# Norm roots and FFN routing exponentials as powers on GpSimd, and all norm scaling on VectorE, in a one-core transformer kernel

### What does this kernel compute?

```python
def layernorm(x, w, b):
    mu = jnp.mean(x, axis=-1, keepdims=True)
    var = jnp.mean(jnp.square(x - mu), axis=-1, keepdims=True)
    return (x - mu) * jax.lax.rsqrt(var + EPS) * w + b
...
hn = layernorm(x, ln1_w, ln1_b)
...
x1 = x + attn
hn2 = layernorm(x1, ln2_w, ln2_b).reshape(s * b, h)
logits = hn2 @ router_w.T
rp = jax.nn.softmax(logits, axis=-1)
topw, topi = jax.lax.top_k(rp, K)                       # 8 experts, K = 2
gates = jnp.sum(jax.nn.one_hot(topi, E, dtype=hn2.dtype) * topw[..., None], axis=1)
hmid = jax.nn.gelu(jnp.einsum('th,ehf->tef', hn2, w1), approximate=False)
y = jnp.einsum('tef,efh->th', hmid * gates[:, :, None], w2)
return x1 + y.reshape(s, b, h)
```

### What was edited?

The iteration for the reciprocal root on VectorE is replaced by two GpSimd instructions, an addition of epsilon and a power with exponent -0.5. The exponentials of the FFN's two routings become powers of e on GpSimd. ScalarE no longer scales any group of a norm; VectorE scales all four. The GpSimd stream is reordered for this, and two constant tiles are set up.

```diff
+            def norm_rsqrt(j):
+                pool.wait_ge(dve_st, j + 1)
+                if j:
+                    pool.wait_ge(dve_hn, j)
+                link(pool.tensor_scalar(rstd[:], stat2[:, :, 1], EPS, None, ALU.add))
+                pool.tensor_tensor(rstd[:], rstd[:], minus_half[:], ALU.pow).then_inc(pool_rs, 1)
+
+            def route_exp(c):
+                pool.wait_ge(dve_ld, HALVES + c + 1)
+                if c:
+                    pool.wait_ge(dve_gates, c)
+                pool.tensor_tensor(expo[:], euler[:], rt[:, 0], ALU.pow).then_inc(pool_re, 1)
...
-            for n in range(FB // 4):
+            pool.memset(minus_half[:], -0.5).then_inc(pool_const, 1)
+            pool.memset(euler[:], E_BASE).then_inc(pool_const, 1)
+            pool.wait_ge(pool_const, 5)
+            for n in range(FB // 4 - 1):
                 weight_low(n)
+            norm_rsqrt(0)
+            weight_low(FB // 4 - 1)
             for r in range(RT):
                 spread_values(0, r)
+            norm_rsqrt(1)
             soft_sum(0, 0)
             residual_bias(0)
...
-            for r in range(RT - 1):
-                soft_sum(1, r)
+            soft_sum(1, 0)
+            norm_rsqrt(2)
+            soft_sum(1, 1)
+            soft_sum(1, 2)
+            route_exp(0)
             residual_bias(1)
             residual_in(0)
+            norm_rsqrt(3)
             residual_in(1)
+            route_exp(1)
...
         def _(act):
-            def norm_apply(j):
-                slot, c = j // HALVES, j % HALVES
-                act.wait_ge(dve_rs, j + 1)
-                if c:
-                    act.wait_ge(pe_hT, j)
-                for g in range(GROUPS // 2):
-                    ins = nc.scalar.activation(hn[:, slot, g], (y_tok, x1_tok)[slot][:, c, g], ACT.Identity,
-                                               scale=lnw[:, 1, g:g + 1], bias=lnw[:, 3, g:g + 1])
-                ins.then_inc(act_hn, 1)
...
-            norm_apply(0)
...
-            norm_apply(1)
...
-            norm_apply(2)
...
-            route_exp(2, 1.0)
...
-                if i == 4:
-                    norm_apply(3)
...
-                if i == 12:
-                    route_exp(3, 1.0)
...
         def _(dve):
...
-                dve.wait_ge(act_re, j + 1)
+                dve.wait_ge(*((act_re, j + 1) if j < HALVES else (pool_re, j - HALVES + 1)))
...
                 for g in range(GROUPS):
                     ins = dve.bn_aggr(stat2[:, g], stat6[:, g])
-                link(ins)
...
+                ins.then_inc(dve_st, 1)
 
             def norm_apply(j):
 
                 slot, c = j // HALVES, j % HALVES
                 if c:
                     dve.wait_ge(pe_hT, j)
-                for g in range(GROUPS // 2, GROUPS):
+                dve.wait_ge(pool_rs, j + 1)
+                for g in range(GROUPS):
                     ins = dve.tensor_scalar(hn[:, slot, g], (y_tok, x1_tok)[slot][:, c, g], stat2[:, g, 0:1],
-                                            lnw[:, 1, g:g + 1], ALU.subtract, ALU.mult)
+                                            rstd[:, g:g + 1], ALU.subtract, ALU.mult)
                 ins.then_inc(dve_hn, 1)
```

More of the change, by code:

```diff
@@ L14 @@
+import math
 from contextlib import ExitStack
@@ L20 @@
 F32R = mybir.dt.float32r
-I32 = mybir.dt.int32
 ALU = mybir.AluOpType
@@ L47 @@
 HD = D // HEADS
+E_BASE = math.e
 HG = 4
@@ L52 @@
 MASKED = -1e30
-RSQRT_SEED = 0x5F3759DF
-HALLEY = 3 / 8
 ROW_BQ, ROW_BK, ROW_BV, ROW_LN1W, ROW_LN1B, ROW_LN2W, ROW_LN2B = range(7)
@@ L153, in build @@
         stat2 = sb("stat2", [P, GROUPS, 2])
-        lnw = sb("lnw", [P, 4, GROUPS])
+        rstd = sb("rstd", [P, GROUPS])
+        euler = sb("euler", [P, GROUPS, E])
+        minus_half = sb("minus_half", [P, GROUPS])
         top = sb("top", [P, E // K, GROUPS, E])
@@ L169, in build @@
                              "ld_w1", "ld_w2"))
-        pool_const, pool_chain, pool_yb, pool_vx, pool_xo, pool_w1 = (
-            sem(s) for s in ("pool_const", "pool_chain", "pool_yb", "pool_vx", "pool_xo", "pool_w1"))
+        pool_const, pool_chain, pool_yb, pool_vx, pool_xo, pool_w1, pool_rs, pool_re = (
+            sem(s) for s in ("pool_const", "pool_chain", "pool_yb", "pool_vx", "pool_xo", "pool_w1",
+                             "pool_rs", "pool_re"))
         act_cols, act_x, act_proj, act_g, act_gT, act_y, act_hT, act_qk, act_exp, act_pT = (
@@ L189, in build @@
         act_k, act_hh = sem("act_k"), sem("act_hh")
-        act_v, act_lg, act_hn, pool_sum, dve_sum, dve_mid, dve_rs, pe_lg = (
-            sem(s) for s in ("act_v", "act_lg", "act_hn", "pool_sum", "dve_sum", "dve_mid", "dve_rs", "pe_lg"))
+        act_v, act_lg, pool_sum, dve_sum, dve_mid, dve_st, pe_lg = (
+            sem(s) for s in ("act_v", "act_lg", "pool_sum", "dve_sum", "dve_mid", "dve_st", "pe_lg"))
         st_out = sem("st_out")
@@ L279, in residual_bias @@
                     pool.wait_ge(ld_proj, 48)
-                pool.wait_ge(act_hn, c + 1)
                 pool.wait_ge(dve_hn, c + 1)
@@ L355, in gate_leaky, with route_exp @@
                 nc.scalar.activation(leaky[:, k % 2], b_h0[:], ACT.Prelu, alpha=LEAK).then_inc(act_g, 1)
-            def norm_apply(j):
-                slot, c = j // HALVES, j % HALVES
-                act.wait_ge(dve_rs, j + 1)
-                if c:
-                    act.wait_ge(pe_hT, j)
-                for g in range(GROUPS // 2):
-                    ins = nc.scalar.activation(hn[:, slot, g], (y_tok, x1_tok)[slot][:, c, g], ACT.Identity,
-                                               scale=lnw[:, 1, g:g + 1], bias=lnw[:, 3, g:g + 1])
-                ins.then_inc(act_hn, 1)
-            def route_exp(j, scale):
+            def route_exp(j):
                 act.wait_ge(dve_ld, j + 1)
-                nc.scalar.activation(expo[:], rt[:, 0], ACT.Exp, scale=scale).then_inc(act_re, 1)
+                nc.scalar.activation(expo[:], rt[:, 0], ACT.Exp, scale=0.5).then_inc(act_re, 1)
             def route_T(j):
@@ L471, in _ @@
             nc.scalar.copy(logit_g[:], b_t[:, 0:E]).then_inc(act_lg, 1)
-            route_exp(0, 0.5)
+            route_exp(0)
             x_in(1)
@@ L487, in _ @@
             gate_leaky(1, 2)
-            norm_apply(0)
             norm_T(0)
             gate_leaky(1, 3)
-            route_exp(1, 0.5)
+            route_exp(1)
             q_copy(0)
@@ L569, in route_max @@
                 if j >= 1:
-                    dve.wait_ge(act_re, j)
+                    dve.wait_ge(act_re, min(j, HALVES))
+                if j > HALVES:
+                    dve.wait_ge(pool_re, j - HALVES)
                 dve.wait_ge(pe_log, j + 1)
@@ L640, in norm_stats @@
                 link(ins)
-                if j:
-                    dve.wait_ge(act_hn, j)
                 for g in range(GROUPS):
                     ins = dve.bn_aggr(stat2[:, g], stat6[:, g])
-                link(ins)
[L647 to L668, removed]
+                ins.then_inc(dve_st, 1)
             def norm_apply(j):
@@ L789, in _ @@
             norm_stats(0)
-            norm_rsqrt(0)
             norm_apply(0)
@@ L806, in _ @@
             norm_stats(1)
-            norm_rsqrt(1)
             norm_apply(1)
@@ L818, in _ @@
             norm_stats(2)
-            norm_rsqrt(2)
             norm_apply(2)
@@ L830, in _ @@
             norm_stats(3)
-            norm_rsqrt(3)
             norm_apply(3)
@@ L941, in norm_T @@
             def norm_T(j):
-                pe.wait_ge(act_hn, j + 1)
                 pe.wait_ge(dve_hn, j + 1)
```

### What does the profiler show before the change?

The page is one execution under the profiler, slowest core; times in us unless marked ns, Lnnn a source line. Parts: engine busy times, 40 slices in busy tenths (PEclk is TensorE's granted clock), DMA queues, the critical chain, the costliest instruction groups (busy, mean ns, idle before and its releaser), DMA issues.

```text
span 148.2 us, 3619 instructions
## 1 busy us (share of the span) xinstructions
PE 127.7 (86%) x1456; PEld 104.4 (70%) x1456; DVE 82.5 (56%) x289; ACT 65.5 (44%) x115; POOL 36.0 (24%) x64
## 2 busy tenths in 40 slices
PE   0997599999789996898998849999997999999950
PEld 0666468777458964676776628989995998999940
DVE  3465446968655979733599492864264334433360
ACT  3633442343862333666145575175367333443300
POOL 6400014400001999325980650300000000000000
PEclk9999999999999999999999999999999999999996
DMA  3655950000000000000000000000000020000002
GB/s 101 150 158 156 330 172 4 0 2 0 0 4 4 0 0 7 0 4 7 4 2 4 0 0 0 4 0 0 0 4 0 0 53 22 2 0 0 0 9 62
DMA packets 7678, 4.70 MB, mean 32 GB/s; under 512 B 2519, under 2 KB 7150, under 8 KB 7662
## 3 DMA queue, kind: packets, MB, share of 16 engines
q1 hardware_dynamic: 7110, 4.22, 10.1%
q10 hardware_dynamic: 552, 0.26, 0.6%
HBM read 3.95 MB, written 0.52 MB: 30 GB/s over the span
## 4 chain that ended last, share of the span: by engine, by line
PE 57%; DVE 12%; ACT 11%; SPq 6%; issue 6%; DMA 4%; DVEq 0%; ACTq 0%
PE b_o L1068 10%; PE b_t L1068 7%; PE b_y L915 6%; DMA bo<-in_L_ffn_out_proj_b 4%; PE b_s L854 4%; PE b_s L858 3%; PE b_h L854 3%; PE b_s L855 3%; PE b_h L855 3%; PE b_h L858 3%; SPq L220 2%; PE b_w L900 2%; DVE stat L639 2%; ACT hn L364 2%; PE b_y L864 2%
## 5 line engine op out<-in xcount | busy, mean ns | idle before, releaser
L445 ACT ACTIVATE p<-b_s 128x512 f32<-128x512 f32 x24 | 14.0, 597 | 16.9 <-PE b_s L858 16.3
L1068 PE MATMUL b_o<-w_s,p 128*128 128x128 f32 x128 | 15.7, 275 | 0.0
L1068 PEld LDWEIGHTS b_o<-w_s,p 128*128 128x128 f32 x128 | 15.3, 192 | 0.4
L743 DVE SCALAR_TENSOR_TENSOR x_tok<-b_o,gates,x_tok 128x128 f32<-128x128 f32 x32 | 9.0, 345 | 10.9 <-PE b_o L1068 10.8
L1068 PEld LDWEIGHTS b_t<-w_s,p 128*128 128x128 f32 x116 | 14.1, 191 | 0.6
L318 POOL TENSOR_TENSOR w_l<-w_s,w_h 128x512 fp32r<-128x512 f32 x4 | 5.1, 1280 | 38.0 <-ACT w_h L468 38.0
L1068 PE MATMUL b_t<-w_s,p 128*128 128x128 f32 x116 | 14.2, 275 | 0.0
L743 DVE SCALAR_TENSOR_TENSOR x_tok<-b_t,gates,x_tok 128x128 f32<-128x128 f32 x28 | 7.9, 344 | 9.5 <-PE b_t L1068 9.4
L854 PE MATMUL b_s<-h_h,w_h 128*128 128x512 f32 x24 | 10.9, 452 | 2.4 <-ACT p L445 2.4
L291 POOL TENSOR_TENSOR vx<-vc,vmask 128x512 f32<-128x512 f32 x8 | 9.9, 1267 | 4.3 <-ACT vc L421 4.3
L355 ACT ACTIVATE leaky<-b_h 128x512 f32<-128x512 f32 x10 | 6.0, 598 | 11.1 <-PE b_h L858 10.7
(11 more groups left out here) (222 smaller groups left out, 273.6 us busy)
## 6 DMA issues: line engine op xcount, KB each, us to landing
w_s<-in_L_ffn_w SPq DMA_DIRECT2D x1, 1024.0 KB, 8.0
x_tok<-in_x SPq DMA_DIRECT2D x6, 64.0 KB, 2.2
out<-x_tok SPq DMA_DIRECT2D x6, 64.0 KB
wgate<-in_L_cond_w_gate SPq DMA_DIRECT2D x1, 256.0 KB, 3.5
wup<-in_L_cond_w_up SPq DMA_DIRECT2D x1, 256.0 KB, 3.8
wdown<-in_L_cond_w_down SPq DMA_DIRECT2D x1, 256.0 KB, 2.6
proj<-in_L_ffn_in_proj_w SPq DMA_DIRECT2D x1, 192.0 KB, 2.6
x_tok<-in_x ACTq DMA_DIRECT2D x2, 64.0 KB, 2.3
```

The costliest lines, as they stand in the source:

```text
L445: nc.scalar.activation(p[:, k % RING], b_h[c][i][:], ACT.Gelu).then_inc(act_gel, 1)
L743: ins = dve.scalar_tensor_tensor(x_tok[:, c, g], b_e[e % 2][:, g * D:(g + 1) * D], gates[:, c, g, e:e + 1], x_tok[:, c, g], ALU.mult, ALU.add)
L1068: return pe.matmul(dst, p[:, (FB * c + i) % RING, g * P:(g + 1) * P], w2_s[:, i], start=first, stop=(u == 1), skip_group_check=True)
```

### What were the times without the change?

| what | value |
|---|---|
| median of three runs | 148.79 us |
| the profiled execution | 149.97 us, span 148.2 us |
| TensorE busy (matmul) | 127.7 us, 86% |
| VectorE busy | 82.5 us, 56%, 289 instructions |
| ScalarE busy | 65.5 us, 44%, 115 instructions |
| GpSimd busy | 36.0 us, 24%, 64 instructions |
| granted TensorE clock, mean | 0.992 |
| chain that ended last, by engine | PE 57%, DVE 12%, ACT 11%, SP's queue 6%, issue 6%, DMA 4% |

### What happened to the run time?

Run time went up by 2.9%.

The changed kernel takes 153.53 us (median; 152.19 to 156.68) against 148.62 us before, a ratio of 1.0289 with a 95% interval of 1.0211 to 1.0367. It is slower by 2.9%, where 145.6 us was forecast. The profiled execution took 153.42 us, with a span of 151.6 us and a mean granted clock of 0.967; before it was 149.97 us, 148.2 us and 0.992.

A forecast was written before the change was run, and what follows sets the result against it. TensorE was taken to bound the kernel over most of the span; 1.44 + 0.40 + 0.2 + 0.6 + 0.96 = 3.6 us, counted as 3.2 us after give-back, made 148.8 - 3.2 = 145.6 us, range 143.5 to 148.6.

The forecast's parts named there:

- the step on the FFN's two exponentials: FFN routing exponentials moved from ScalarE to GpSimd: neither touches ScalarE there, counted as 0.6 us and 0.96 us gained.
- the first routing: First FFN routing exponential: off ScalarE, the probability copy and Gelus behind it can start sooner by about 0.6 us.
- The strongest rival: Powers of 2 us per 128x4 and 5 us per 128x32 tile delay half 1's attention output: about 152 us, chance 0.10.
- Norm 1: TensorE's transposes of the scaled norm: norm ready near 56.5, before TensorE's queue ends, so the whole 1.44 us wait goes.
- Norm 2: TensorE's transposes of the scaled norm: the idle time of 0.40 us before them goes.
- Norm 0: TensorE's wait at this norm: at most 0.3 us goes, counted as 0.2 us in the sum.
- Second routing: Second FFN routing exponential: its 1.28 us table loads leave the Gelu stream, saving the 0.96 us that TensorE idles.
- The norm part: Roots on GpSimd, scalings on VectorE: terms of 1.44, 0.40 and 0.2 us; norm 3 hides under expert matmuls.

### Why was the prediction wrong?

Forecast were 145.6 us and a gain of 2%; measured was a loss of 2.9% (153.53 against 148.62 us).

**The main cause** is the power of the first FFN routing (that of half 0) on GpSimd, 5.44 us for a 128x32 tile. The gates that need it stand, by VectorE's program order, ahead of the attention output of half 1, for which TensorE waited 5.66 us. With that one exponential put back on ScalarE (0.23 us) the kernel took 0.9922 of the kernel before, and with additions in the place of both 128x32 powers (0.25 us each) 0.9897; the changed kernel takes 1.0289.

**The step that failed** is the step on the FFN's two exponentials, "on GpSimd neither touches ScalarE", from which 0.6 us were counted as gained for the first routing. It is true, and the term left the price of the instruction out: the sum priced a 128x4 power (0.9 us for the addition and power with handovers) and gave the 128x32 power no term. The strongest rival named the right chain, the gates holding up half 1's attention output, at 5 us for each 128x32 tile and with 152 us as its time. (It also had 2 us for each 128x4 power and norms longer than before; the power took 1.04 us, and the norms together were no loss.) It was given a tenth. What would have weighed more: no row had a power, and the forecast took a 128x4 one for two to three additions. Measured are 1.04 us at 4 columns and 5.44 us at 32, so some 0.157 us for each further column ((5.44 - 1.04) / 28), if the two forms, a constant exponent in the first and a constant base in the second, cost alike. An addition takes 0.25 us at 32 columns and 0.75 us at 256, or 0.0022 us a column. A power was 5.44 / 0.25, some 22 times an addition of its size.

**What the forecast did not have: the clock.** After the 5.66 us of idle time TensorE ran at a mean granted clock of 0.58 for 5 us. With the wait filled by dummy matmuls the clock stayed at 1.00, and the same work took 8.80 instead of 10.57 us (8.82 us in the kernel before): 1.77 us of the loss, by the traces. In time that kernel took 1.0271 of the kernel before, against 1.0289 unfilled, so the measured times do not confirm it. The Trainium skill, TensorE: Matmul & The Clock Gate, "What's actually happening", has the array throttled by default and released by activity, with 1.2 and 2.4 GHz as its two states; the trace agrees, with matmuls of 512 columns starting 0.43 us apart behind the wait and 0.23 us apart later.

**And the shared port.** Behind the power GpSimd has two 128x512 additions of 1.26 us, and two of the small VectorE instructions beside them are held until one ends: the masked product (the exponentials of the chosen experts alone) took 1.24 us (0.19 us in the second routing) and ended as the first addition did, and the gates took 0.88 us (0.19 us) and ended as the second did. From that product to the attention output's end lie 3.65 us, against 1.90 us with the exponential on ScalarE, where the additions were over; so I estimate 1.75 us of the 5.66 us of waiting as this. The Trainium skill, SBUF — State Buffer, "Who interferes with whom", calls the port pair that VectorE and GpSimd share an exclusive lock, for which a VectorE instruction with two inputs in SBUF contends with a GpSimd instruction that reads SBUF; the trace agrees for these two. No run moved the additions away, so the port's share is read from the traces and not shown by an experiment.

**Norm 1 (the attention norm of half 1), 1.44 us: right.** TensorE's wait for it went from 1.44 us to nothing. The handover, addition and power took 1.55 us from statistics to scaling, against 0.9 us in the forecast, and the scalings 1.94 us, against at most 1.5 us; the transposes had that much room. The wait before came in good part from GpSimd, and not from the number of steps. In norm 0 of the kernel before each of the last two of the ten steps took 0.16 us, and in its norm 1 they took 1.21 and 0.65 us, beside GpSimd's additions:

```profile
56.10 1.29 POOL L282 TENSOR_TENSOR y_tok<-y_tok,bo 128x512 f32<-128x512 f32 x1
56.20 1.21 DVE L667 SCALAR_TENSOR_TENSOR lnw<-lnw 128x4 f32<-128x4 f32 x1
57.33 0.75 POOL L303 TENSOR_TENSOR fold<-prob 128x256 f32<-128x256 f32 x1
57.45 0.65 DVE L668 SCALAR_TENSOR_TENSOR lnw<-stat,lnw 128x4 f32<-128x4 f32 x1
```

**Norm 2 (the FFN norm of half 0), 0.40 us: wrong in sign.** The wait grew to 0.89 us. The four scalings took 2.01 us, where at most 1.5 us were forecast. GpSimd began a sum of the softmax (0.74 us at 75.53) as it handed over the root, and the second scaling began only at 76.27, where that ended; the other three took 1.33 us beside its further sums. In norm 0, with GpSimd idle, four scalings took 1.11 us.

**Norm 0 (the attention norm of half 0), 0.2 us: right** (the wait of 0.27 us is gone).

**Second routing (the FFN's, half 1), 0.96 us: right in kind, too small.** From norm 3's transposes to the last accumulation the changed kernel needs 43.34 us and needed 44.60 us. That gain of 1.3 us came with a power as long as the first one; its result was not needed before it was there.

**The norm part by itself** (the roots on GpSimd and all scaling on VectorE) was worth less than the 2.0 us forecast. With both FFN exponentials on ScalarE the kernel took 1.0075 of before, though its trace is ahead until 84 us: the clock fell to 1.2 GHz at two waits of 0.89 and 1.45 us. With those waits filled it took 0.9950, against 0.9973 for the kernel before filled likewise. A gain of 0.3 us by these ratios, or 0.6 us by the traces, is likely; the intervals do not settle it.

**Without the dear power** the forecast would still have been too high. The kernel with additions in the place of the two 128x32 powers has every other part of the change, and it gained 1.0% where some 2% were forecast. Its trace shows where most of the rest went: norm 2 waits longer, and the 0.6 us of the first routing are nearly all lost again at a wait of 0.49 us for the attention output.

The account of the change, in the traces: +5.7 us wait (the port's part in it) and +1.8 us clock, less 1.2 us from the norms (norm 0 among them), less 0.6 us for the Gelus that start sooner (3.24 us behind the last probability transposes, 3.84 us before), less 1.3 us at the second routing, or +4.4 us. The ratio gives 148.62 x 0.0289 = +4.3 us.

### What carries over to other kernels?

Before an operation is moved to an engine that no row shows doing it, find its price at the size it will have; if there is none, let a dear price have a good share of the chances. A long instruction on an idle engine is free only where its reader stands behind work that takes longer: look at what follows the reader in its own in-order queue, not only at when the value is needed. A wait of TensorE can also cost what the clock loses after it, and an engine that has just handed over a value may block the reader through the port they share, as norm 2 did.

### What did the runs show of the hardware?

- A power on GpSimd is dear, and more so in the larger tile: 1.04 us for 128x4 and 5.44 us for 128x32, the same to a nanosecond in both executions of the latter (5436 and 5437 ns), on different data. The former had a constant exponent, the latter a constant base; that the size alone makes the difference wasn't tried.
- VectorE's reductions (0.69 us), replacements of the top values (0.16 us each) and accumulations from PSUM ran undisturbed beside the 5.44 us power (four accumulations took 1.13 us at 112.58, as elsewhere), while two-input instructions from SBUF and the tensor-scalar scalings were held beside GpSimd's additions. No VectorE instruction of these latter kinds stood beside the 5.44 us power, so whether it would be held there isn't shown.
- The same two waits of 0.9 and 1.45 us, half a microsecond apart, brought the clock down in one profiled run (0.72 between 86 and 90 us) and not in another (1.00). What decides it isn't shown.
